# A row maximum over two key blocks, taken for three of four query columns as the second block plus the positive part of a difference block

**Profile.** How to read it: one execution, slowest core, us unless ns; L and a number is a source line. 1 busy time by engine, 2 the same in 40 slices (tenths; PEclk the granted TensorE clock), 3 DMA queues, 4 the chain that set the end, 5 groups by cost and what they waited for, 6 DMA issues and landing times.

```text
span 1135.4 us, 25300 instructions
## 1 busy us (share of the span) xinstructions
PE 1069.5 (94%) x10329; PEld 371.3 (33%) x10329; DVE 1009.9 (89%) x1122; ACT 949.7 (84%) x1760; POOL 100.0 (9%) x174
## 2 busy tenths in 40 slices
PE   3986999999999999999999999999999999999997
PEld 1541232323232323232323232323232322344455
DVE  7899999999999999999999999999999999213653
ACT  3750999999999999999999999999999999887510
POOL 6760000000000000000000000000000000000241
PEclk8895899999999999999999999999999999999999
DMA  5442006010101010101010201010101010200000
GB/s 167 131 125 57 18 18 109 18 47 18 47 18 46 18 46 18 47 18 47 18 47 18 47 18 46 18 46 19 47 17 47 18 35 2 47 1 1 1 1 19
DMA packets 42855, 43.31 MB, mean 38 GB/s; under 512 B 23083, under 2 KB 35225, under 8 KB 42611
## 3 DMA queue, kind: packets, MB, share of 16 engines
q1 hardware_dynamic: 41787, 41.63, 14.3%
q10 hardware_dynamic: 952, 0.07, 0.1%
HBM read 32.82 MB, written 8.45 MB: 36 GB/s over the span
## 4 chain that ended last, share of the span: by engine, by line
DVE 71%; PE 22%; ACT 3%; issue 2%; DMA 1%; POOL 0%; POOLq 0%; SPq 0%; DVEq 0%; ACTq 0%
DVE space L937 69%; PE AC L1306 4%; PE PS L1293 3%; PE AC L1412 2%; PE PS L1229 2%; PE PS L1534 2%; PE PS L1398 2%; PE PS L1546 1%; ACT probs L721 1%; PE PS L1483 1%; PE PS L1556 1%; PE AC L1182 1%; DMA space<-in_ctx 1%; PE PS L1174 0%; DVE space L848 0%
## 5 line engine op out<-in xcount | busy, mean ns | idle before, releaser
L937 DVE TENSOR_REDUCE space<-PS 128x2 f32<-128x984 f32 (+1 forms) x832 | 913.4, 1178 | 10.0 <-PE PS L1229 9.9
L721 ACT ACTIVATE probs<-PS 128x512 f32<-128x512 f32 x1500 | 812.0, 596 | 42.4 <-PE PS L1293 32.0
L1306 PE MATMUL AC<-probs,v_head 128*32 128x256 f32 x6000 | 476.4, 391 | 0.0
L1229 PE MATMUL PS<-k_op,q_max 64*128 64x492 bf16 (+1 forms) x1664 | 321.1, 379 | 26.9 <-DVE space L937 26.6
L1293 PE MATMUL PS<-q_exp,k_op 64*128 64x512 bf16 x1500 | 301.0, 388 | 8.3 <-ACT probs L721 8.3
L1306 PEld LDWEIGHTS AC<-probs,v_head 128*32 128x32 f32 x6000 | 119.6, 108 | 239.3 <-issue 131.5
L1293 PEld LDWEIGHTS PS<-q_exp,k_op 64*128 64x128 bf16 x1500 | 74.8, 93 | 317.9 <-ACT probs L721 305.5
L1229 PEld LDWEIGHTS PS<-k_op,q_max 64*128 64x128 bf16 x1664 | 95.4, 109 | 87.9 <-DVE space L937 58.3
L776 ACT ACTIVATE probs<-PS 128x512 f32<-128x512 f32 x100 | 53.0, 600 | 12.3 <-PE PS L1398 11.9
L556 POOL TENSOR_TENSOR mparts_all<-negmax,zero 128x8 bf16<-128x8 f32 x16 | 3.2, 202 | 630.0 <-DVE negmax L946 630.0
L814 ACT ACTIVATE k_op<-k_op 128x512 f32<-128x512 f32 x16 | 10.1, 630 | 41.0 <-DVE k_op L1125 41.0
(11 more groups left out here) (193 smaller groups left out, 435.3 us busy)
## 6 DMA issues: line engine op xcount, KB each, us to landing
k_op<-k_parts SPq DMA_DIRECT2D x30, 312.0 KB
k_op<-k_parts SPq DMA_DIRECT2D x30, 192.0 KB
k_parts<-space SPq DMA_DIRECT2D x12, 384.0 KB, 2.9
k_op<-k_parts SPq DMA_DIRECT2D x30, 96.0 KB
q_exp<-q_parts SPq DMA_DIRECT2D x34, 56.0 KB
q_parts<-space SPq DMA_DIRECT2D x7, 256.0 KB, 3.1
q_max<-q_parts SPq DMA_DIRECT2D x32, 56.0 KB
space<-in_ctx SPq DMA_DIRECT2D x1, 1632.0 KB, 8.0
```

The costliest lines, as they stand in the source:

```text
L721: s.activation(probs[:, j % PR, hf * HALF:(hf + 1) * HALF], ST[:, st_bank(h, j, hf), :], ACT.Exp).then_inc(exp_done, 1)
L937: v.tensor_reduce(blockmax_v[par][:, c, kb, :], MU[:, u % 2 * 2:u % 2 * 2 + 2, 0:w], axis=AX.X, op=ALU.max).then_inc(mx_done, 1)
L1229: ins = p.matmul(MU[:, u % 2 * 2 + g, 0:w], q_max[par][rows, :].rearrange("r (p c) -> r c p", c=TA // 2)[:, c, :], k_op[par][rows, n0:n0 + ...
L1306: ins = p.matmul(AC[32 * q:32 * q + VW, c0:c1], v_head[par][:, j, :], probs[:, j % PR, hf * HALF + c0:hf * HALF + c1], start=(k == 0 and p ...
```

**Starting point.**

| | before |
|---|---|
| time, median of 3 runs | 1136.1 us (1136.07 to 1138.23) |
| profiled execution, its own time | 1137.13 us |
| its span | 1135.4 us |
| TensorE busy | 1069.5 us (94%) |
| VectorE busy | 1009.9 us (89%) |
| ScalarE busy | 949.7 us (84%) |
| mean granted clock of TensorE | 0.977 |
| chain that ended last | VectorE 71%, TensorE 22%, ScalarE 3% |

**Task.**

```python
xn, xfn = _layernorm(x, ln_g, ln_b), _layernorm(xf, tln_g, tln_b)
q = (xn @ q_w + q_b).reshape(B, T, H, dh)        # T = 1024, H = 16, dh = 8
k = (xfn @ k_w + k_b).reshape(B, N, H, dh)       # N = 6404
v = (xfn @ v_w + v_b).reshape(B, N, H, dh)
att = jnp.einsum('bthd,bnhd->btnh', q, k) / np.float32(np.sqrt(dh))
w = jax.nn.softmax(att, axis=2)                  # needs the maximum over n
y = jnp.einsum('btnh,bnhd->bthd', w, v).reshape(B, T, D)
```

**Modification.** For three of the four query columns of a head (`RELU`), the last two blocks of 512 keys are no longer reduced one by one. The keys of the last block but one, less those of the last, are made as a block of their own behind the other keys (one more key group, with the weights and the negated weights, `kw_neg`). Its scores (`differences`) go into the ring of the exponentials, behind slots 18, 24 and 30 of the head before; ScalarE writes their positive part to SBUF; and VectorE adds the scores of the last block and takes the maximum in one instruction for each 512 elements, since max(a, b) = b + max(a - b, 0). A head has 49 units in place of 52, and its key blocks are 488 or 512 wide in place of 492 or 496. The first head is done with 52 plain units, and the last has no difference blocks in its own slots.

```diff
+    RELU = (1, 2, 3)
+    D_AT = (18, 24, 30)
+    ND = 2 * len(RELU)
+    UNITS0 = NB * TA // 2
+    UNITS = UNITS0 - len(RELU)
...
+    NR = 2 * NT + ND
...
+    def ring(h, j, hf=0):
+        return h * NR + 2 * j + hf + (2 * len([c for c in D_AT if c < j]) if h < H - 1 else 0)
+
+    def ring_d(h, i, g):
+        return ring(h, D_AT[i], 2) + g
...
+    TAIL = ([(PB + b, c, False) for c in range(TA // 2) if c not in RELU for b in range(2)]
+            + [(PB + 1, c, True) for c in RELU])
...
             def head(h, par, carried=True):
...
+                    if j in D_AT:
+                        i = D_AT.index(j)
+                        if h >= 1:
+                            act.wait_ge(mx_done, relu_used(h, i))
+                        for gg in range(2):
+                            n = ring_d(h, i, gg)
+                            act.wait_ge(st_done, n + 1)
+                            s.activation(relu_d[:, 2 * i + gg, :], ST[:, n % 3, 0:DW],
+                                         ACT.Relu).then_inc(exp_done, 1)
...
             def max_unit(par, h, u):
...
+                i = RELU.index(c)
+                dve.wait_ge(exp_done, ring_d(h - 1, i, 1) + 1)
+                for gg in range(2):
+                    a = gg * (TA // 2) + c
+                    ins = v.tensor_tensor_reduce(relu_d[:, 2 * i + gg, :], MU[:, n % 2 * 2 + gg, 0:w],
+                                                 relu_d[:, 2 * i + gg, :], 1.0, -3.0e38, ALU.add, ALU.max,
+                                                 blockmax[par][:, a, PB:PB + 1])
+                ins.then_inc(mx_done, 1)
...
+            def differences(par, h, i):
...
+                for g in range(2):
+                    rows = slice(KR * g, KR * (g + 1))
+                    n = ring_d(h - 1, i, g)
+                    pe.wait_ge(exp_done, n - 2)
+                    p.matmul(ST[:, n % 3, 0:DW], q_max[par][rows, :].rearrange("r (p c) -> r c p", c=TA // 2)[:, RELU[i], :],
+                             k_op[par][rows, NM:NM + DW], start=True, stop=True).then_inc(st_done, 1)
...
                     scores(par, h, slot)
                     some(slot)
                     behind(slot)
+                    if slot in D_AT:
+                        differences(1 - par, h + 1, D_AT.index(slot))
```

More of the change, by code:

```diff
@@ L56, in xattn_ffn @@
     NB = -(-NM // MB)
-    MAXB = NB * TA
-    UNITS = MAXB // 2
+    PB = NB - 2
+    DW = MB
+    RELU = (1, 2, 3)
[3 more added lines that the diff above has]
+    UNITS = UNITS0 - len(RELU)
+    LEFT_COL, B_COL = NB - 1, NB
     AHEAD = 12
-    NE = 2 * NT
+    NR = 2 * NT + ND
     LEFT_AT = 2
@@ L70, in xattn_ffn @@
     DG = 2
-    ONES = 640
+    ONES = 768
     TE = EARLY * GT
@@ L79, in xattn_ffn, with units_before, unit_of, relu_used @@
     VG = -(-NT // 4)
-    LAST = (H - 1) * 2 * NT
+    LAST = (H - 1) * NR
     DOWN_LAG = FC + 1
     HR = 3
-    def st_bank(h, j, hf):
-        return (h * NE + 2 * j + hf) % 3
+    def ring(h, j, hf=0):
+        return h * NR + 2 * j + hf + (2 * len([c for c in D_AT if c < j]) if h < H - 1 else 0)
+    def ring_d(h, i, g):
+        return ring(h, D_AT[i], 2) + g
+    def units_before(h):
+        return h * UNITS + (UNITS0 - UNITS if h else 0)
+    TAIL = ([(PB + b, c, False) for c in range(TA // 2) if c not in RELU for b in range(2)]
+            + [(PB + 1, c, True) for c in RELU])
+    def unit_of(h, u):
+        return (u // 4, u % 4, False) if h == 0 or u < 4 * PB else TAIL[u - 4 * PB]
+    def relu_used(h, i):
+        return units_before(h) + UNITS - len(RELU) + i + 1
     def chunk(c):
-        return EDGES[c], EDGES[c + 1] - EDGES[c]
+        return (EDGES[c], EDGES[c + 1] - EDGES[c]) if c < NC else (NM, DW)
     def max_block(kb):
-        step = NM // NB // 4 * 4
-        return kb * step, step if kb < NB - 1 else NM - kb * step
+        if kb >= PB:
+            return NM - (NB - kb) * DW, DW
+        step = (NM - 2 * DW) // PB // 4 * 4
+        return kb * step, step if kb < PB - 1 else NM - 2 * DW - kb * step
     def chunk_of(kb):
@@ L104, in group, with tiles @@
     def group(g):
-        return g * MB, min(MB, NM - g * MB)
+        return (NM - (NB - g) * DW, DW) if g >= PB else (g * MB, min(MB, NM - 2 * DW - g * MB))
+    def tiles(g):
+        return range(group(g)[0] // 128, sum(group(g)) // 128)
     q_parts = nc.dram_tensor("q_parts", (H, KR - QR, T), bf16, kind="Internal").ap()
@@ L112, in xattn_ffn @@
     m_parts = nc.dram_tensor("m_parts", (2, 2, T), bf16, kind="Internal").ap()
-    k_parts = nc.dram_tensor("k_parts", (H, DH, 3, NM), bf16, kind="Internal").ap()
+    k_parts = nc.dram_tensor("k_parts", (H, DH, 3, NM + DW), bf16, kind="Internal").ap()
     ctx = ExitStack()
@@ L127, in xattn_ffn @@
         x_sb = sb("x_sb", [128, TA, D])
-        k_op = [sb(f"k_op{i}", [128, NM], bf16) for i in range(2)]
+        k_op = [sb(f"k_op{i}", [128, NM + DW], bf16) for i in range(2)]
         q_exp = [sb(f"q_exp{i}", [128, HALF], bf16) for i in range(2)]
@@ L154, in xattn_ffn @@
         k_rest = space1[:, 2 * FC * T:2 * FC * T + 2 * MB].rearrange("p (i n) -> p i n", i=2)
+        relu_d = space1[:, 2 * FC * T + 2 * MB:2 * FC * T + 2 * MB + ND * DW].rearrange("p (i n) -> p i n", i=ND)
         la_slot = space1[:, 2 * FC * T:2 * FC * T + 4 * T].rearrange("p (s m t) -> p s m t", s=SLOTS, m=2)
@@ L185, in xattn_ffn @@
         vw_sb = sb("vw_sb", [128, D])
+        kw_neg = sb("kw_neg", [128, D])
         qw_sb = sb("qw_sb", [D, D])
@@ L240, in xattn_ffn @@
                  "v_ps v_ready q_stored lt_ps lt_ready lk_ps lk_ready lv_ps lv_ready lrep_ready "
-                 "ls_ps ls_copied ls_ready prep_ps prep_ready "
+                 "kw_neg_ready ls_ps ls_copied ls_ready prep_ps prep_ready "
                  "lz_ready lp_ready lpt_ps lpt_ready y_ps y_sum var1_done sd1_done "
@@ L245, in xattn_ffn @@
         S = {n: sem(n) for n in names}
-        k_loaded = [[sem(f"k_loaded{i}_{c}") for c in range(NC)] for i in range(2)]
+        k_loaded = [[sem(f"k_loaded{i}_{c}") for c in range(NC + 1)] for i in range(2)]
         y_stored = [sem(f"y_stored{i}") for i in range(2)]
@@ L297, in _ @@
                     sp.dma_start(k_op[i][KR * gg:KR * gg + QR, :].rearrange("r (b n) -> r b n", n=ONES),
-                                 ones_t[:, :].unsqueeze(1).to_broadcast([QR, NM // ONES, ONES])).then_inc(S["ones_in"], 16)
+                                 ones_t[:, :].unsqueeze(1).to_broadcast([QR, (NM + DW) // ONES, ONES])).then_inc(S["ones_in"], 16)
             q_rows = q_parts[:, 0:6 * DH, :].rearrange("h (d j b) t -> h d j b t", j=3, b=2)
@@ L361, in _ @@
                     store_k(1)
-                if gi + 2 < NB:
+                if gi + 2 <= NB:
                     store_k(gi + 2)
@@ L370, in _ @@
                 load_chunk(1, 1, c)
+            sp.wait_ge(kg_stored[NB % 2], 16 * (NB // 2 + 1))
+            load_chunk(1, 1, NC)
             def load_ffn():
@@ L403, in head_loads @@
             def head_loads(h, par, more):
-                sp.wait_ge(st_done, h * NE + 2)
+                sp.wait_ge(st_done, ring(h, 0, 2))
                 if more:
@@ L415, in head_loads @@
                     if more:
-                        sp.wait_ge(st_done, h * NE + 2 * (EDGES[c + 1] // 128))
+                        sp.wait_ge(st_done, ring(h, EDGES[c + 1] // 128 - 1, 2))
                         load_k(par, h + 2, *chunk(c), k_loaded[par][c])
+                        if c == 0:
+                            load_chunk(par, h + 2, NC)
             def store_sums(h, par):
@@ L509, in ctx_norm @@
                 pool.wait_ge(S["cstat_ready"], 1 + (gi >= DS))
-                for j in range(gi * GT, min(gi * GT + DG, NT)):
+                for j in tiles(gi)[:DG]:
                     ins = g.tensor_scalar(ctx_sb[:, j, :], ctx_sb[:, j, :], stat[:, 0, j:j + 1],
@@ L527, in left_max_copy @@
             def left_max_copy(par, h):
-                g.tensor_copy(blockmax[par][:, :, NB:NB + 1], left_max[:, :, bass.ds(h, 1)]).then_inc(lm_ready, 1)
+                g.tensor_copy(blockmax[par][:, :, LEFT_COL:LEFT_COL + 1], left_max[:, :, bass.ds(h, 1)]).then_inc(lm_ready, 1)
             ctx_norm(3)
-            for gi in range(NB):
+            for gi in range(NB + 1):
                 n0, w = group(gi)
                 c, o = gi // 2, (gi % 2) * MB
+                if gi == NB - 3:
+                    pool.wait_ge(S["w_in"], 4 * 16)
+                    g.tensor_scalar(kw_neg[:, :], kw_sb[:, :], -1.0, 0.0, ALU.mult, ALU.add).then_inc(S["kw_neg_ready"], 1)
                 pool.wait_ge(S["k_hi"], gi + 1)
@@ L640, in ctx_norm @@
                 act.wait_ge(S["cstat_ready"], 1 + (gi >= DS))
-                if gi * GT + DG >= NT:
+                if len(tiles(gi)) <= DG:
                     return
-                for j in range(gi * GT + DG, min(gi * GT + GT, NT)):
+                for j in tiles(gi)[DG:]:
```

(75 more changed lines are left out.)

**Outcome.** The kernel now needs 2.6% more time.

The kernel after takes 1165.7 us (median of 4 runs, 1164.6 to 1167.7), before 1136.2 us in the same comparison: 1.0255 times the time before, with a 95% interval of 1.0239 to 1.0271. That is 29.5 us slower.

What follows compares the result with a forecast made beforehand. TensorE, without room for VectorE's gain, was taken to bound the kernel: a head loses 1.8 us and gains 3.1 us of ring stalls, 1.3 us more, about 20 us in all less overlapping stalls; forecast 1154 us, in 1134 to 1166.

Steps and rivals of the forecast that it cites:

- What bounds the loop: TensorE's slots in a head: each repeats after 1.10 us without a recorded wait, so 50 slots need 55 us by themselves.
- 1.8 us a head: TensorE's gain per head: ScalarE's idle 0.97 and 0.60 us at two slots holding two units, and one unit, 0.2 us.
- VectorE's own saving: VectorE in a head: 46 reductions and six fused instructions need about 54.7 us, 2.7 us less.
- The detour: Difference blocks in the three-bank ring: 0.23 us for the pair plus 0.8 us stall, three times, 3.1 us a head.
- Nothing else queued: TensorE behind the difference pair: about 0.8 us of stall until the first positive part ends, with no other work queued.
- The strongest way to the other side: ScalarE runs ahead and hides the ring stall: a head takes 56.3 us, the kernel 1121 us; faster 0.17.
- The sum: A head: 57.4 - 1.8 + 3.1 = 58.7 us, 1.3 us more; over 14 heads 18 us.
- its last line: The kernel's total: 1154 us, in 1134 to 1166; faster 0.17, same 0.07, slower 0.76.

**Why the prediction was right on the direction and short on the size.**

The main cause: at three places of a head a pair of difference blocks joins the exponentials in a ring of three PSUM banks, and ScalarE has two more reads to do, 0.97 us, among those by which it frees banks for TensorE. TensorE, which had no time to spare, is held up by about 1.15 us at each of 45 places: 0.23 us for the added matmuls, the rest waiting for ScalarE. With the difference matmuls and the positive parts left out, and all else of the change kept, the kernel took 1115.9 us in place of 1165.7. So the detour costs 49.8 us, and what the change gives elsewhere is about 21 us (1115.9 against 1137.0 before, in the same comparison). Counted in the traces from the first exponential to the end, the detour costs 51.6 us, which is 1.15 for each place. Either half of it alone keeps most of the 49.8 us: with the difference matmuls left out and the positive parts taken from SBUF, outside the ring, the kernel took 1153.5 us (37.6 of the 49.8 us), and with the difference matmuls in the ring and the positive parts cut to 16 of 512 columns 1149.3 us (33.4 us).

**What bounds the loop.** The prediction said that a slot of TensorE takes 1.10 us without any wait, so that VectorE, first in the chain of waits before the change, had a rival right behind it, and that relief of VectorE would bring only what the two slots with two units wait, and one unit less. Shown: without differences a head took 55.72 us, 1.67 less than the 57.39 before, and when VectorE was relieved of a further 38 us in the whole kernel, a head took 55.68 us and the kernel 1118.3 us. The prediction's 1.8 us a head was 0.13 too much. VectorE's own saving, 2.7 us a head by the prediction, is 36 us less busy time over the kernel, 2.4 us for each of 15 heads.

**The detour.** The prediction gave each of the three places of a head 0.23 us for the pair of difference matmuls and 0.8 us for the stall until the first positive part is done, 3.1 us a head. A place measured 1.15 us, 3.46 us a head (59.18 us in the change against 55.72 without differences). The mechanism is the forecast one, the second score matmul of the next slot is released by the first positive part; the size of the term was 0.12 us a place too small. ScalarE, still busy with the slot's exponentials, began the positive part 0.50 us after the pair (271.16 to 271.66) and not 0.43, and the score matmul began 0.65 us after that and not 0.60. The prediction had no wait in front of the first score matmul of the next slot. There is one, for the exponential before the positive part, so that it begins 0.46 us after the pair and not 0.23; but it lies within the 1.15 us and adds nothing to them. Split by experiments: with the positive parts alone a place cost 0.89 us, with the matmuls alone (the positive part cut to 16 of 512 columns) 0.74 us. They sum to 1.63, more than the 1.15 of both together. That the two waits partly cover each other is argued: with the positive parts alone TensorE waits one slot later, and in the change that later slot shows no wait.

**Nothing else queued.** The prediction put the stall down to TensorE having nothing behind the pair. That was only a small part: with the slot's four products issued between the pair and the next scores, the kernel took 1158.3 us, a place 0.96 us, for the wait came back in front of the second difference matmul. What decides is the order of reads on ScalarE. A bank is written only when ScalarE has read what was in it, so with three banks TensorE is at most three blocks of scores ahead, one slot and a half, and two more reads held it up in both positions tried.

**The strongest way to the other side** was that ScalarE ran ahead and hid the stall. ScalarE had time on average (106 instructions at 0.495 us are 53 us in a head of 57 us), but the spare time is 0.11 us in each slot of 1.10, and a place asks for two reads, 0.97 us, at once.

**The sum.** 1.3 us more a head was forecast and 1.8 measured: 0.13 us less gain, and 0.36 us more for the three places. The difference of the profiled spans, 27.9 us, is 1.3 us before the first exponential, 0.5 us in the first head, 23.4 us in the 13 heads behind it and 2.7 us in the last head of the loop, which pays for its places and has little of the gain. The prediction's own terms give 14 x 1.3 = 18 us and 3.1 us for that last head, 21 us before the added key group; it wrote about 20, and by its last line kept 18, for stalls that overlap. In the measured head none did: the places lie 7.7 us apart, and each cost the whole 1.15 us. So 1154 us was forecast, 1165.7 came, just inside the range.

Not tried: the six blocks spread over six slots, and a ring of four banks (as it stands the kernel has three banks for the ring, four for the units and one for the sums). That the depth of the ring sets the price is therefore argued and not shown.

**What to carry to other kernels.**

Before you relieve the engine that the chain of waits names, read the period of a repeating stretch on the next engine: where it shows no wait and the same period, the relief is worth only the places at which it did wait, here 1.67 us a head of the 2.4 us taken off VectorE. And work moved to an engine with free time on average is not free when the busy chain waits for that engine's other work: ScalarE's idle time was there, but in pieces of 0.11 us, and the added work came in pieces of a microsecond. It didn't even have to pass through the shared banks to cost 0.89 us a place. Count the banks of the ring, and ask which instruction of the next slots waits for one that now stands behind the added work.

Look also for a place of that kind in the trace that you have. The kernel before had one in every head, where ScalarE copies the sums, 0.47 us from its start to the next exponential's (L1293 are the scores):

```profile
233.80 0.39 PE L1293 MATMUL PS<-q_exp,k_op 64*128 64x512 bf16 x2
...
234.26 0.39 PE L1293 MATMUL PS<-q_exp,k_op 64*128 64x512 bf16 x1
235.25 0.39 PE L1293 MATMUL PS<-q_exp,k_op 64*128 64x512 bf16 x1 [0.59 <-ACT probs L721]
...
236.77 0.39 PE L1293 MATMUL PS<-q_exp,k_op 64*128 64x512 bf16 x2
```

The second score matmul began 0.99 us behind the first, and the two slots took 2.97 us in place of 2.20. The products of the first are held back there too, and how much of the 0.77 us is theirs wasn't separated.

**What the runs showed of the hardware.**

The fused sum-and-maximum over 512 elements, one operand in PSUM and one in SBUF, shows as 0.68 us and starts every 0.61 us, its accumulator read of 0.08 us being a row of its own. The Trainium skill says in "VectorE: DVE Perf Modes", section "Two Vector instructions with no wait between them", that an operation which also writes out its accumulator is two instructions; the trace agrees. The accumulator read and the next fused instruction both start at 276.94; no run here has the instruction without the read, so what the read adds to the 0.61 us isn't shown.

ScalarE's positive part over 16 of 512 columns took 0.26 us for two, against 1.08 us for two whole ones, and exponentials interleaved with positive parts show no loading of tables between them.

In a slot whose second score matmul is late, the unit matmuls start together with it (272.31 and 272.32) and not 0.23 us after it. From the late score matmul to the products are 0.53 us, as many as from the score pair to the products in a plain slot (270.06 to 270.59), so that nothing more is lost behind the wait.
